# Expert rows added to the residual by accumulating scatters in DRAM

### What does this kernel compute?

```python
# x: 4 x 1024 x 128 float32
x = x + layernorm(attn(layernorm(x)))          # 16 heads of 8, projection 2048 -> 128
z = layernorm(x)
h = z + ln1(z) @ attn_w.T                       # residual rows
t = ln2(h)                                      # 4096 tokens of 128
top_vals, top_idx = top_k(t @ gate_w.T, 2)      # 2 of 8 experts
rw = softmax(top_vals)                          # the two weights of a token
out = sum over its two experts e of rw_e * ((silu(t @ gate_e.T) * (t @ up_e.T)) @ down_e.T)
x = x + layernorm(h + out)
```

### Which lines change?

The two rows of a token are no longer kept apart. Residual rows are stored to `sum_dram` as they are finished, and every expert tile is added to them there by a scatter that accumulates (`compute_op=ALU.add`). Two rows of one token lie in different tiles, so each scatter waits until the one ahead of it has landed. The weight of a row is applied on VectorE, in the product of silu and up: a weight column is stored as column 129 of the normalised rows in `zn_dram`, the gather brings it along, and one small instruction for each tile turns it into the first or second choice's weight. A gather now waits for `rows_lo` of the tile four back, where it waited for the transpose. The end loads one array instead of two; it has eight pieces instead of six, and VectorE does the additions to `x_sb`.

```diff
-END = tuple(slice(n, m) for n, m in zip((0, 4, 8, 16, 24, 28), (4, 8, 16, 24, 28, NT)))
+END = tuple(slice(n, m) for n, m in zip((0, 2, 6, 11, 16, 21, 26, 30), (2, 6, 11, 16, 21, 26, 30, NT)))
...
-        zn_dram = dram("zn_dram", [NB * T, C])
+        zn_dram = dram("zn_dram", [NB * T, C + 1])
-        back_dram = dram("back_dram", [TOPK * NB * T + NTILE * P, C])
+        sum_dram = dram("sum_dram", [NB * T + P, C])
...
             def store_rows(m):
...
+                need(sp, sum_stored, 16 * m)
+                sp.dma_start(sum_dram[m * RB * P:(m + 1) * RB * P, :].rearrange("(n p) c -> p n c", p=P),
+                             acc[:, m * RB:(m + 1) * RB, :]).then_inc(sum_stored, 16)
+
+            def store_weights(i, n):
+
+                sp.wait_ge(comb_ready, i + 1)
+                sp.dma_start(zn_dram[n.start * P:n.stop * P, C:C + 1].rearrange("(n p) c -> p n c", p=P),
+                             comb[:, n].unsqueeze(2), allow_slow_non_contiguous=True).then_inc(comb_stored[i], 16)
...
             for i, n in enumerate(END):
-                for k in range(TOPK):
-                    choices = slice((k * NT + n.start) * P, (k * NT + n.stop) * P)
-                    sp.dma_start(back[k][:, n, :], back_dram[choices, :].rearrange("(n p) c -> p n c", p=P)).then_inc(back_loaded[i], 16)
+                sp.dma_start(acc[:, n, :], sum_dram[n.start * P:n.stop * P, :].rearrange("(n p) c -> p n c", p=P)).then_inc(back_loaded[i], 16)
...
             def gather(n, written):
-                need(pool, rows_psum, n - UNROLL + 1)
+                need(pool, rows_lo_ready, n - UNROLL + 1)
...
-            def scatter(n):
+            def scatter(n, stored):
                 pool.wait_ge(y_ready, n + 1)
-                pool.indirect_dma_start(back_dram[:], bass.IndirectOffsetOnAxis(row_of[:, n:n + 1], 0),
-                                        y_sb[n % UNROLL], None).then_inc(y_stored[n % UNROLL], 16)
+                if n:
+                    pool.wait_ge(y_stored[(n - 1) % UNROLL], 16 * ((n - 1) // UNROLL + 1))
+                pool.indirect_dma_start(stored, bass.IndirectOffsetOnAxis(sum_row_of[:, n:n + 1], 0),
+                                        y_sb[n % UNROLL], None, compute_op=ALU.add).then_inc(y_stored[n % UNROLL], 16)
...
-            for i in range(NEND + 1):
-                if i < NEND:
-                    root(END[i], LAST_ROOT + i)
-                if i >= 2:
-                    n = END[i - 2]
-                    pool.wait_ge(norm_done, 3 + i)
-                    pool.tensor_tensor(x_sb[:, n, :], x_sb[:, n, :], acc[:, n, :], ALU.add).then_inc(out_ready, 1)
+            for i in range(NEND):
+                root(END[i], LAST_ROOT + i)
...
-            def scale(i):
-                act.wait_ge(back_loaded[i], 16 * TOPK)
-                for n in range(END[i].start, END[i].stop):
-                    ins = act.activation(back[0][:, n, :], back[0][:, n, :], ACT.Copy, scale=comb[0][:, n:n + 1])
-                ins.then_inc(back_scaled, 1)
...
-                    dve.tensor_tensor(inner[s % 2], silu_g[s % 2], gu_a(j, 1) if phase_a else ps_gu[s % 2][:, 1, :],
-                                      ALU.mult).then_inc(inner_ready, 1)
+                    dve.scalar_tensor_tensor(inner[s % 2], silu_g[s % 2], weight[s], gu_a(j, 1) if phase_a else ps_gu[s % 2][:, 1, :],
+                                             ALU.mult, ALU.mult).then_inc(inner_ready, 1)
...
+                    dve.scalar_tensor_tensor(weight[s], weight_sign[:, bass.ds(j, 1)], rows[s][:, C:C + 1], weight_off[:, bass.ds(j, 1)],
+                                             ALU.mult, ALU.add)
...
             for i in range(NEND + 1):
                 if i < NEND:
-                    dve.wait_ge(back_loaded[i], 16 * TOPK)
-                    for n in range(END[i].start, END[i].stop):
-                        ins = dve.scalar_tensor_tensor(acc[:, n, :], back[1][:, n, :], comb[1][:, n:n + 1], acc[:, n, :],
-                                                       ALU.mult, ALU.add)
-                    done(ins)
-                    dve.wait_ge(back_scaled, i + 1)
-                    done(dve.tensor_tensor(acc[:, END[i], :], acc[:, END[i], :], back[0][:, END[i], :], ALU.add))
+                    dve.wait_ge(back_loaded[i], 16)
                     moments(acc, END[i])
                 if 1 <= i < NEND:
                     negative_bias(END[i - 1], LAST_ROOT + i - 1)
+                if i >= 2:
+                    dve.wait_ge(norm_done, 3 + i)
+                    add_x(END[i - 2])
```

More of the change, by code:

```diff
@@ L147, in build @@
         spare_row = sb("spare_row", [P, NTILE])
+        weight_sign = sb("weight_sign", [P, NTILE])
+        weight_off = sb("weight_off", [P, NTILE])
+        comb = sb("comb", [P, NT])
+        gap_sum = sb("gap_sum", [P, NT])
         ln_sb = sb("ln_sb", [P, 4])
@@ L162, in build @@
         token_of = sb("token_of", [P, NTILE], I32)
-        row_of = sb("row_of", [P, NTILE], I32)
+        sum_row_of = sb("sum_row_of", [P, NTILE], I32)
         work_a = sb("work_a", [P, TOPK, NA, E])
@@ L178, in build @@
         tile_ea = sb("tile_ea", [P, NTA], I32)
-        lists_a = [sb(f"lists_a{i}", [P, NTA]) for i in range(6)]
+        lists_a = [sb(f"lists_a{i}", [P, NTA]) for i in range(5)]
         start_scope = ExitStack()
@@ L184, in build @@
         start_scope.close()
-        back_scope = ExitStack()
-        back = [sb(f"back{k}", [P, NT, C], F32, back_scope) for k in range(TOPK)]
-        back_scope.close()
         gu_hi = sb("gu_hi", [P, E, 2 * F], F32R)
@@ L220, in build @@
         down_sb = sb("down_sb", [P, E, FB, C])
-        rows, rows_t, y_sb = ([sb(f"{what}{i}", [P, C])[:] for i in range(UNROLL)] for what in ("rows", "rows_t", "y_sb"))
+        rows = [sb(f"rows{i}", [P, C + 1])[:] for i in range(UNROLL)]
+        weight = [sb(f"weight{i}", [P, 1])[:] for i in range(UNROLL)]
+        rows_t, y_sb = ([sb(f"{what}{i}", [P, C])[:] for i in range(UNROLL)] for what in ("rows_t", "y_sb"))
         rows_hi = [sb(f"rows_hi{i}", [P, P], F32R)[:] for i in range(UNROLL)]
@@ L228, in build @@
         work = sb("work", [P, TOPK, NT, E])
-        comb = [sb(f"comb{i}", [P, NT]) for i in range(TOPK)]
         slot_b = [sb(f"slot_b{i}", [P, TOPK, NT]) for i in range(3)]
@@ L236, in build @@
         rank_b = sb("rank_b", [P, NT + 1, E])
-        lists_b = [sb(f"lists_b{i}", [P, NTB]) for i in range(6)]
+        lists_b = [sb(f"lists_b{i}", [P, NTB]) for i in range(5)]
         tiles_e = sb("tiles_e", [P, E])
@@ L346, in build @@
         y_stored = [sem(f"y_stored{i}") for i in range(UNROLL)]
-        back_scaled = sem("back_scaled")
+        comb_ready = sem("comb_ready")
+        comb_stored = [sem(f"comb_stored{i}") for i in range(2)]
+        sum_stored = sem("sum_stored")
+        tail_sum_stored = sem("tail_sum_stored")
         bias_ready = sem("bias_ready")
@@ L350, in build @@
         out_ready = sem("out_ready")
-        last_out_ready = sem("last_out_ready")
         out_stored = sem("out_stored")
@@ L467, in store_rows @@
                 need(sp, gate_step, N_GATE * m + 4)
-                sp.dma_start(zn_dram[:].rearrange("(m n p) c -> m p n c", p=P, n=RB)[bass.ds(m, 1)].rearrange("a p n c -> (a p) n c"),
+                sp.dma_start(zn_dram[:, 0:C].rearrange("(m n p) c -> m p n c", p=P, n=RB)[bass.ds(m, 1)].rearrange("a p n c -> (a p) n c"),
                              gate_zn[:]).then_inc(zn_stored, 16)
+                need(sp, sum_stored, 16 * m)
[5 more added lines that the diff above has]
+                             comb[:, n].unsqueeze(2), allow_slow_non_contiguous=True).then_inc(comb_stored[i], 16)
             def split_weights(k):
@@ L500, in iteration @@
                         split_weights(HPI * (low - SPLIT_IT) + j)
+                    if low == ITERS - 1 and j == 2:
+                        store_weights(0, slice(0, NA))
             iteration(0, 0)
@@ L507, in _ @@
                 iteration(b * IPB, b * IPB, new_batch=b)
[L508 to L513, removed]
+                for it in range(b * IPB + 1, b * IPB + IPB):
+                    iteration(it, it)
             store_rows(ITERS - ROW_LAST)
@@ L525, in _ @@
                 sp.wait_ge(norm_done, 3 + i)
-                sp.dma_start(zn_dram[n.start * P:n.stop * P, :].rearrange("(n p) c -> p n c", p=P),
+                sp.dma_start(zn_dram[n.start * P:n.stop * P, 0:C].rearrange("(n p) c -> p n c", p=P),
                              zn[:, n.start - TAIL_GATE:n.stop - TAIL_GATE, :]).then_inc(tail_stored, 16)
+                sp.wait_ge(mixed_added, 2 + i)
+                sp.dma_start(sum_dram[n.start * P:n.stop * P, :].rearrange("(n p) c -> p n c", p=P),
+                             acc[:, n, :]).then_inc(tail_sum_stored, 16)
+            sp.dma_start(sum_dram[NB * T:, :], acc[:, TAIL_GATE, :]).then_inc(tail_sum_stored, 16)
+            store_weights(1, slice(NA, NT))
+            sp.wait_ge(tail_sum_stored, 48)
```

(87 more changed lines are left out.)

### What does the profiler show before the change?

How to read it: one execution, slowest core, us unless ns; L and a number is a source line. 1 busy time by engine, 2 the same in 40 slices (tenths; PEclk the granted TensorE clock), 3 DMA queues, 4 the chain that set the end, 5 groups by cost and what they waited for, 6 DMA issues and landing times.

```text
span 1358.1 us, 22535 instructions
## 1 busy us (share of the span) xinstructions
PE 1247.4 (92%) x6841; PEld 965.5 (71%) x6842; DVE 1104.5 (81%) x2330; ACT 1147.7 (85%) x2029; POOL 275.4 (20%) x302
## 2 busy tenths in 40 slices
PE   2999999999999999999999999999999688799970
PEld 1677777777777777777777777777777567688860
DVE  6788888879999998889898899999999747644438
ACT  4999999998999999999999999999896346466645
POOL 6000000000000110101010101011000455566645
PEclk9999999998999999999999999999999799899995
DMA  4751112142221212211111131111112011111125
GB/s 115 259 165 36 36 38 47 39 136 90 67 67 38 52 38 71 67 40 37 49 42 39 36 101 38 48 44 38 40 36 99 16 55 34 32 42 46 46 62 155
DMA packets 63367, 86.18 MB, mean 63 GB/s; under 512 B 9536, under 2 KB 38336, under 8 KB 63136
## 3 DMA queue, kind: packets, MB, share of 16 engines
q1 hardware_dynamic: 58720, 75.60, 19.8%
q0 software_dynamic: 4544, 9.32, 2.5%
HBM read 62.40 MB, written 21.43 MB: 62 GB/s over the span
## 4 chain that ended last, share of the span: by engine, by line
PE 81%; DVE 9%; ACT 4%; issue 3%; DMA 2%; POOL 1%; SPq 0%; DVEq 0%; ACTq 0%
PE ps_acc L747 51%; PE ps_acc L759 8%; PE ps_s L711 7%; PE ps_s L942 6%; PE ps_acc L928 4%; PE ps_acc L921 2%; ACT e_full L1083 2%; DVE acc L1243 2%; DVE stats L1190 1%; DVE e_lo L1495 1%; DVE acc L1200 1%; PE ps_acc L765 1%; PE ps_acc L950 1%; PE ps_acc L788 1%; DMA back<-back_dram 1%
## 5 line engine op out<-in xcount | busy, mean ns | idle before, releaser
L1083 ACT ACTIVATE e_full<-ps_s 128x1024 f32<-128x1024 f32 x512 | 523.3, 1042 | 40.0 <-PE ps_s L711 35.8
L747 PE MATMUL ps_acc<-e_hi,val_hi 128*128 128x512 f32 x1024 | 433.4, 423 | 2.8 <-DVE e_lo L1492 2.5
L1091 ACT ACTIVATE e_hi<-e_full 128x1024 fp32r<-128x1024 f32 (+1 forms) x512 | 410.0, 869 | 0.0
L747 PE MATMUL ps_acc<-e_lo,val_hi 128*128 128x512 f32 x1024 | 404.5, 395 | 0.0
L747 PE MATMUL ps_acc<-e_hi,val_lo 128*128 128x512 f32 x1024 | 403.5, 394 | 0.0
L1492 DVE TENSOR_TENSOR e_lo<-e_full,e_hi 128x1024 fp32r<-128x1024 f32 x256 | 312.5, 1221 | 46.5 <-ACT e_hi L1091 44.5
L1495 DVE TENSOR_TENSOR e_lo<-e_full,e_hi 128x1024 fp32r<-128x1024 f32 x256 | 311.6, 1217 | 0.0
L747 PEld LDWEIGHTS ps_acc<-e_hi,val_hi 128*128 128x128 f32 x1024 | 194.0, 189 | 93.0 <-issue 55.9
L747 PEld LDWEIGHTS ps_acc<-e_hi,val_lo 128*128 128x128 f32 x1024 | 194.5, 190 | 45.4
L747 PEld LDWEIGHTS ps_acc<-e_lo,val_hi 128*128 128x128 f32 x1024 | 195.0, 190 | 32.8
L1490 DVE CAST e_hi<-e_full 128x512 fp32r<-128x512 f32 x256 | 107.6, 420 | 55.3 <-ACT e_full L1083 45.2
(11 more groups left out here) (222 smaller groups left out, 1283.7 us busy)
## 6 DMA issues: line engine op xcount, KB each, us to landing
stack_l<-xt_dram SPq DMA_DIRECT2D x128, 128.0 KB
stack_r<-xt_dram SPq DMA_DIRECT2D x256, 64.0 KB
xt_dram<-staged SPq DMA_DIRECT2D x12, 512.0 KB, 6.1
w_head<-w_attn SPq DMA_DIRECT2D x64, 64.0 KB, 1.8
gu_raw<-gu_w SPq DMA_DIRECT2D x8, 512.0 KB, 4.1
val_hi<-xn_dram SPq DMA_DIRECT2D x6, 512.0 KB, 3.8
val_lo<-xn_dram SPq DMA_DIRECT2D x6, 512.0 KB, 4.7
x_sb<-x SPq DMA_DIRECT2D x4, 512.0 KB, 6.5
```

What stands on the lines that cost most here:

```text
L747: last = pe.matmul(ps_acc[j % 2][:, half, :], v[val][:, s, :], e[ring][:, 2 * side + half, :], start=(i == 0 and side == 0 and n == 0), st ...
L1083: act.activation(e_full[:, slot % 2, 2 * side:2 * side + 2, :], ps_s[:, 2 * side:2 * side + 2, :], ACT.Exp, scale=SCALE, accum_out=z_sum[j ...
L1091: act.activation(e_hi[g % RING][:, units, :], e_full[:, slot % 2, units, :], ACT.Copy).then_inc(hi_act, 1)
```

### How fast was the old version?

| what | value |
|---|---|
| time, median of 3 runs | 1361.76 us (1359.69 to 1363.96) |
| profiled execution: its time, its span | 1360.03 us, 1358.1 us |
| PE busy, whole span | 1247.4 us (92%) |
| VectorE, ScalarE, GpSimd busy | 1104.5, 1147.7, 275.4 us |
| 1099 to 1177 us (stage A): PE busy of 78 | 68.12 us |
| 1192 to 1316 us (stage B): PE busy of 124 | 123.66 us |
| 1316 to 1358 us (end): PE, VectorE, ScalarE, GpSimd busy of 42 | 0, 30.37, 20.64, 18.75 us |
| 1316 to 1358 us: share of time of the DMA engines | 0.58 |
| statistics, 128x128, VectorE (L1190) | 280 ns each over both stages, 0.87 us for four in a row |
| aggregation, VectorE (L1193) | 0.38 us for four in a row |
| addition 128x512, VectorE (L1689) | 0.69 us |

### Faster or slower?

Slower: a run takes 6.0% more time than it did.

The changed kernel takes 1441.65 us (median of 4 runs, 1439.91 to 1445.07) against 1361.08 us before, measured beside it: 1.0597 times as long, 95% interval 1.0569 to 1.0626. It is 80.6 us slower, and the time lies above the stated range. The profiled execution has a span of 1443.3 us, 85.2 us more than before.

A forecast was written before the change was run, and what follows sets the result against it. TensorE was taken to set the second expert stage's pace before the change, the scatter chain after it. Terms -12 + 24 + 4 + 3 gave about +19 us; the likeliest time was put a little under that, 1376 us, range 1352 to 1402.

The forecast's parts named there:

- the direction: Whole kernel: slower than before, at a chance of 0.56, against 0.34 for faster and 0.10 for within 0.3%.
- a chain of landings: Second expert stage: each scatter waits for the previous landing, so one starts every 3.35 us instead of 2.82.
- Landing of an accumulating scatter: Both expert stages: 3.1 us from start to landing, an estimate between 2.6 (read and write overlapped) and about 3.9 (in sequence).
- From a landing to the next start: Scatter chain: 0.25 us between one scatter's landing and the start of the next.
- The second stage: Second expert stage: 46 tiles x 0.53 us, 24 us, plus about 4 us for its last scatters spreading out.
- The first stage: First expert stage: only its last scatters are held up, delaying the second stage by about 3 us.
- The end: Behind the last scatter: halved loads and less adding and scaling cut 39 us to about 27, 12 saved.
- Weight column, later gather, extra stores: Residual-row and weight stores hide under attention, the weight column's VectorE work under TensorE; GpSimd, which gathers, had slack.
- the forecast sum of +19: Whole kernel: -12 at the end, +24 and +4 in the second stage, +3 from the first, about +19 us.

### Why was the prediction wrong?

The main cause of the 80.6 us is the wait for the landing of the scatter ahead: it made the round trip of one accumulating scatter the time between two scatter starts, the beat, in both expert stages. With that wait moved one scatter back, by accumulating into two arrays by turns and loading one of them, the kernel took 1363.48 us instead of 1441.65. The four combinations, in us; those that wait for the one two ahead use two arrays by turns, and all but the 1441.65 leave out part of the sum. That one is from another session, in which the kernel before took 1361.08 us and not 1358.61:

| | waits for the one ahead | waits for the one two ahead |
|---|---|---|
| accumulating | 1441.65 | 1363.48 |
| plain | 1369.31 | 1347.64 |

The wait costs 78 us where scatters accumulate and 22 where they are plain; accumulating costs 72 us in the chain and 16 outside it. Together they cost 94 us, where 22 and 16 add up to 38, because they lie in one loop: the 1.0 us that accumulating adds to a landing is hidden as long as nobody waits for the landing, and paid for each tile when somebody does. Of the 16 us outside the chain 12 are the second stage, 133.8 us between its first and last scatter instead of 121.7: there GpSimd needs 3.19 us for a gather and an accumulating scatter, more than TensorE's 2.82 us for a tile.

The prediction had the direction right, at a chance of 0.56, and the mechanism in the second stage, a chain of landings. It failed in the size of the loop and in where the chain binds. Its terms, one by one, against the profiled execution:

- **Landing of an accumulating scatter, forecast 3.1 us.** The median is 3.3, and 3.2 to 3.4 for most of the second stage. A small miss.
- **From a landing to the next start, forecast 0.25 us.** Measured 0.74 to 0.77, in the accumulating chain and in the plain one. This is the step that failed in the beat: the prediction gave no row for the quarter of a microsecond. In the kernel before, 0.28 us lay between the end of a copy to `y_sb` and the scatter that it released; a wait for a landing with the start of a scatter behind it stood in no row. Together the beat is 4.0 to 4.1 us, forecast 3.35.
- **The second stage, forecast +28 us** (24 for the beat, 4 for its last scatters). Measured +66.5 between its first and last scatter, 187.9 us where it was 121.4: 45 intervals at 4.17 us on average, where the kernel before had 2.70.
- **The first stage, forecast +3 us.** Measured +31.9 between its first and last scatter, the other step that failed. The forecast let the chain delay only the last scatters of this stage and gave its price to the 46 tiles of the second. But the first stage's tiles were a mere 3.2 us apart before (77.1 us for 24 intervals), so a beat of 4.1 binds there as well. Besides, GpSimd took 2.2 to 2.56 us to issue seven scatters in a row there, which landed in 3.8 to 4.9 us where the profile has the landing. Two others, issued in 1.6 us beside the stores of the last residual rows, landed in 5.4 and 5.0. With two arrays by turns and the wait for the one two ahead, the first stage fell back to 81 us, accumulating or plain.
- **The end, forecast 12 us shorter.** Measured 16.7 shorter (22.6 us from the first load, 39.2 before), in the right direction and undersized.
- **Weight column, later gather, extra stores: forecast as hidden.** In the second stage the weight column and the later gather are: with plain scatters into two arrays by turns it took 121.7 us against 121.4. In the first stage some 4 us remained in that kernel, which the runs did not assign. The last three stores of residual rows did not hide under attention, where the forecast had them: they were issued from 1109.1 to 1115.5 us, in the first expert stage, beside the two slowest landings. What they cost was not tried.

The first stage's 28.9 us beyond its forecast and the second stage's 38.5, less 4.7 at the end, with 3.6 in the other stretches, make up the 66 us between the forecast sum of +19 and the profiled difference of 85.2.

What would have brought the forecast near: 25 + 46 tiles in one chain, and a loop written down with every piece between one start and the next. With the beat as measured, 69 intervals of 4.05 us inside the two stages are 279 us, where the kernel before needed 77 + 121 = 198. That difference of 81 us, less 16.7 at the end, is already 64.

The Trainium skill, page "DMA: Bandwidth & Descriptors", section "Two DMAs through the same engine are not ordered", says that the issuing engine has to wait on the first transfer's semaphore and that the same queue is no substitute. The change orders its scatters in this way, and its trace shows the price: a beat of 4.0 to 4.1 us, of which 3.3 are the landing. The same page, section "Anatomy of one DMA — SWDGE (gpsimd) path", gives about 2.0 us fixed plus bytes over 436 GB/s, by which 64 KB are an estimated 2.15 us. The plain scatter's 2.26 us lies near it; the accumulating one's 3.3 us does not, and the measurement decides.

### What carries over to other kernels?

When transfers that went side by side are put into a chain, write the loop out: start to landing, landing to the end of the wait, end of the wait to the next start. Compare that sum with the beat of every stage that the chain runs through, not of the last one alone, since bandwidth says nothing about it (the DMA engines stood at 24%). If the order is needed only between transfers that touch the same rows, two targets used by turns let each transfer wait for the one two ahead: here that was worth 78 us of 1442, with the second target's addition at the end left out. An instruction stream that issues both the chained transfers and the next stage's loads passes the delay on to that stage: here the second stage's row lists were ready at 1200.2 us, and its first gather, behind the last scatters of the first stage in GpSimd's stream, started at 1212.5.

### What did the hardware show beyond expectation?

- An accumulating indirect scatter of 128 rows of 512 bytes took GpSimd 1.59 us to issue, a plain one 0.98. That made GpSimd's cycle with one gather 3.19 us, above TensorE's 2.82, in the kernel that accumulated into two arrays by turns.
- The queue of GpSimd's transfers counted 12,496 packets with accumulating scatters and 4,544 with plain ones into the same two arrays, each for 9.35 MB: 112 more for each scatter.
- Between the end of the wait for a landing and the start of the next scatter lay 0.70 to 0.73 us in which GpSimd ran nothing recorded, with or without accumulating. In the kernel before, where a copy to `y_sb` released the scatter, 0.28 us lay between them. What fills the longer pause was not tried.
- A releaser can be named wrongly. In the changed kernel some scatters are put down to VectorE's copy to `y_sb`, yet they start the same 0.74 us behind a landing. One example in the chain of waits of the changed kernel:

```profile
1397.14 3.36 DMA sum_dram<-y_sb,sum_row_of
1400.51 0.03 issue
1400.56 0.04 issue
1400.60 0.30 DVE y_sb L1576
1400.90 0.34 issue
1401.24 3.34 DMA sum_dram<-y_sb,sum_row_of
```

The scatter at 1397.14 lands at 1400.50 and the next starts 0.74 us later. The copy in between waited for the same landing, since it needs a free buffer; it fills the gap and doesn't cause it.
